# Ten instead of eight units of the shared expert ahead of the routed groups of a mixture-of-experts stage

## What was changed

`FIRST` is the number of shared units that stand ahead of the groups in the list of units. It goes from 8 to 10, so that 6 instead of 8 are left for behind the groups. Every engine's program follows the same list. Since VectorE adds a chunk of routed results behind each of the first six late shared units, it now does so behind all six that are left.

```diff
@@ -1246,7 +1246,7 @@
     HC = EH // P
     WIDE = 2 * P
     UNITS = TOKENS // WIDE
-    FIRST = UNITS // 2
+    FIRST = UNITS * 5 // 8
     RING = 3
     HELD = 4
     ROW = D + 2
```

## What the kernel has to compute

```python
flat = hidden.reshape(T, d)                       # 4096 x 256
router_probs = jax.nn.softmax(flat @ router_w + router_b, axis=-1)
topk_probs, topk_idx = jax.lax.top_k(router_probs, 2)
weights = jnp.zeros_like(router_probs).at[jnp.arange(T)[:, None], topk_idx].add(topk_probs)
sh = jax.nn.gelu(flat @ sw1 + sb1, approximate=False)          # 256 -> 512
shared_out = sh @ sw2 + sb2                                    # 512 -> 256
h1 = jax.nn.gelu(jnp.einsum('td,edh->teh', flat, rw1) + rb1[None], approximate=False)
expert_out = jnp.einsum('teh,ehd->ted', h1, rw2) + rb2[None]
mixed = jnp.einsum('ted,te->td', expert_out, weights)
return shared_out + mixed
```

## The kernel as it stood

| What | us |
|---|---|
| median of 3 runs (lowest, highest) | 3418.54 (3409.83, 3421.42) |
| the profiled execution's own time | 3415.74 |
| its span in the trace | 3413.9 |
| TensorE (PE) busy | 2674.2 (78%) |
| VectorE (DVE) busy | 2361.4 (69%) |
| ScalarE (ACT) busy | 1713.4 (50%) |
| GpSimd (POOL) busy | 479.5 (14%) |

### Its profile

The page is one execution under the profiler, slowest core; times in us unless marked ns, Lnnn a source line. Parts: engine busy times, 40 slices in busy tenths (PEclk is TensorE's granted clock), DMA queues, the critical chain, the costliest instruction groups (busy, mean ns, idle before and its releaser), DMA issues. The chain is left out here.

```text
span 3413.9 us, 50652 instructions
## 1 busy us (share of the span) xinstructions
PE 2674.2 (78%) x12743; PEld 1585.1 (46%) x12880; DVE 2361.4 (69%) x8033; ACT 1713.4 (50%) x4263; POOL 479.5 (14%) x641
## 2 busy tenths in 40 slices
PE   5776577877777877777777775689989689868999
PEld 3454233333333333333333333568878556645665
DVE  3544899999999999999999985411212877884342
ACT  2221887888888888878888870112212210101221
POOL 3111000000000000000000000063563024420000
PEclk9776687888888888888888987579999789988999
DMA  1222310110111111111011103134654100000000
GB/s 25 93 80 93 62 49 27 47 49 25 49 31 43 44 30 49 41 33 47 27 49 41 26 11 111 36 138 148 207 176 156 67 1 1 1 29 7 13 13 19
DMA packets 131770, 186.87 MB, mean 55 GB/s; under 512 B 23851, under 2 KB 100098, under 8 KB 126355
## 3 DMA queue, kind: packets, MB, share of 16 engines
q1 hardware_dynamic: 118019, 125.14, 12.5%
q0 software_dynamic: 13456, 58.89, 5.1%
HBM read 126.92 MB, written 68.32 MB: 57 GB/s over the span
## 5 line engine op out<-in xcount | busy, mean ns | idle before, releaser
L705 ACT ACTIVATE sgn<-X,nthr 128x512 bf16<-128x512 f32 x1024 | 723.0, 707 | 109.2 <-DVE nthr L902 107.5
L569 PE MATMUL psS_at<-k_ring,q_ring 128*128 (+1 forms) x959 | 418.7, 489 | 231.1 <-DVE Z L1013 117.4
L569 PEld LDWEIGHTS psS_at<-k_ring,q_ring 128*128 (+1 forms) x1024 | 105.8, 108 | 641.9 <-issue 551.5
L712 ACT ACTIVATE PT<-psT_at 128x512 f32<-128x512 f32 x512 | 289.9, 589 | 186.3 <-PE psT_at L621 179.6
L705 ACT ACTIVATE sgn<-X,thr 128x512 bf16<-128x512 f32 x512 | 363.1, 712 | 14.0 <-DVE X L813 12.4
L813 DVE TENSOR_SCALAR_CACHE_REDUCE X<-psS_at 128x512 f32<-128x512 f32 x512 | 336.6, 686 | 42.9 <-PE psS_at L569 28.9
L806 DVE TENSOR_SCALAR_CACHE_REDUCE M<-X,thr 128x512 bf16<-128x512 f32 x512 | 359.7, 741 | 0.0
L597 PE MATMUL psS_at<-M,push 128*128 128x512 bf16 x512 | 223.5, 437 | 128.3 <-DVE Z L973 127.9
L615 PE MATMUL psT_at<-turn,Z 128*128 128x128 bf16 x2048 | 244.2, 254 | 39.8 <-ACT PT L712 20.1
L615 PEld LDWEIGHTS psT_at<-turn,Z 128*128 128x128 bf16 x2048 | 187.4, 116 | 166.6 <-issue 80.4
L618 PE MATMUL psT_at<-maxT,pick 24*128 24x128 bf16 x2048 | 237.2, 246 | 0.0
(11 more groups left out here) (360 smaller groups left out, 4956.4 us busy)
## 6 DMA issues: line engine op xcount, KB each, us to landing
q_ring<-q_parts SPq DMA_DIRECT2D x256, 64.0 KB, 2.3
k_ring<-k_parts SPq DMA_DIRECT2D x256, 64.0 KB, 2.2
moe_in<-empty_row SPq DMA_DIRECT2D x32, 314.4 KB
group_rows<-moe_in SPq DMA_DIRECT2D x39, 258.0 KB, 5.2
v_rows<-v_stage SPq DMA_DIRECT2D x8, 1024.0 KB, 4.3
v_now<-v_rows SPq DMA_DIRECT2D x32, 256.0 KB, 3.3
moe_rows<-moe_out SPq DMA_DIRECT2D x8, 1024.0 KB, 8.5
q_parts<-parts SPq DMA_DIRECT2D x16, 384.0 KB, 2.6
```

The source lines that it names most:

```text
L569: return nc.tensor.matmul(psS[:, i, :], flat(ring[0][:, bass.ds(r, 1), i * P:(i + 1) * P]), flat(ring[1][:, bass.ds(r, 1), :]), start=True ...
L705: nc.scalar.activation(sgn[:, 1 if which else 0, ST * u + i, :], X[:, held, ST * u + i, :], ACT.Sign, bias=bias, accum_out=cnt[:, which, S ...
L712: nc.scalar.activation(PT[:, u, j, :], psT[:, j % 2, :], ACT.Exp).then_inc(s["exped"], 1)
```

## On the chip

Change in run time: -0.27%.

| | before | after |
|---|---|---|
| median, us (lowest to highest) | 3417.38 (3409.46 to 3423.87), 20 runs | 3406.37 (3403.86 to 3412.48), 20 runs |
| ratio to before, 95% interval | | 0.9973 (0.9966 to 0.9979) |
| span of the profiled execution, us | 3413.9 | 3404.9 |

The kernel is faster. The ratio says 9.2 us (0.27% of 3417.38), between 7.2 and 11.6; whether that is over 0.3% the interval leaves open. The medians themselves lie 11.0 us apart. Each kernel was traced once.

The account below looks back on a forecast made before the run. TensorE was taken to set the pace except while waiting for rows and at the end, where VectorE closes the stage; 13.8 + 2.2 = 16 us earlier, about 10.5 us gained: 3408 us, 8 times in 10 between 3401 and 3415.

Parts of the forecast that it names:

- Two units into the gap: Before the first group: two shared units, 13.8 us of TensorE work, fill its 14.77 us wait, leaving about 1 us.
- The fast pace behind the gap: Behind TensorE's wait: 16 multiplies at the fast pace save 1.75 us, transposes some 0.45; groups about 2.2 us earlier.
- The first group's rows arrive when they did before: Scatters and load of rows don't depend on the shared units, so the first turn stays at 2306.94 us.
- VectorE hands part of it back: Stage's end: VectorE adds eight chunks with two units fewer to hide them; about 10.5 of 16 us gained.
- The longer rest of TensorE, the way to the other side: Before the next stage: rest some 14 us, not 9, keeps later clock low, for about 3424 us; chance of slower 0.04.

## Afterwards

### Why the prediction was right

The main cause of the gain is that two units of the shared expert, 6.91 us of TensorE each, now run while TensorE would wait for the first group's rows: the wait went from 14.77 to 3.09 us, TensorE's end came 15.0 us earlier in the stage (473.04 to 458.05 us after the first scatter of rows), and the stage became 9.6 us shorter (482.34 to 472.74). That agrees with the 9.2 us (7.2 to 11.6) of the timed runs. What was put forward was 10.5 us in the stage and a total of 3408 us, and 3406.37 was measured. The total was counted from a median of 3 runs, 3418.54; over 20 runs the kernel before took 3417.38. So the gain in the stage is the better test of the prediction than the total.

**Two units into the gap, 13.8 us.** Right as TensorE's gain; what was left of the wait was put too low. About 1 us was to be left and 3.09 was. Of the difference 1.34 us are the rows, which came later (below). The other 0.8 is TensorE, which had finished the shared units 94.98 us after the first scatter, where its time before (81.96) and the 13.8 make 95.8; that costs nothing, as the rows set the end of the wait. With nine units ahead in place of eight the wait fell to 8.35 us, with ten to 3.09, with twelve to nothing. The stage shrank with the wait up to ten (7.0 and 9.6 us), and grew again with twelve, where nothing was left to fill: 477.70 us, 5.0 us more than with ten. Eleven was not tried.

**The fast pace behind the gap, 2.2 us.** Right for the kernel after: the 16 multiplies took 3.62 us in place of 5.37, the four transposes 0.66 in place of 1.12. From the first turn to TensorE's end it was 16.33 us less (376.31 to 359.98), where 13.8 + 2.2 = 16 had been put. But this term isn't sure in every execution: with the additions of the routed chunks left out and ten ahead, the same multiplies took 5.31 us behind a wait of 3.21 us. The traces don't show what decides between the two, so that this term came in full in the traced execution was partly luck.

**The first group's rows arrive when they did before.** This step was off, by a little. The first turn (TensorE's transposes of the first group's rows) came 98.07 us after the first scatter in place of 96.73, 1.34 us later, and that was lost. It more than accounts for the 0.9 us between the 10.5 forecast and the 9.6 measured in the stage: TensorE's time behind the first turn and what VectorE handed back came out some 0.5 us better than forecast. The scatters were issued at the same pace, the last one starting 86.36 us after the first (86.30 before). What came later was their landing: SyncE, which waits for all of them, issued the first load 94.89 us after the first scatter in place of 93.58. The Trainium skill, page Perfetto Trace Analysis, section DMA Instruction — SWDGE (GPSIMD), says that the profiler ends such an instruction when the last descriptor is written, not when the data has moved; the trace agrees: the last scatter's row ends at 2302.49 us and the load that waits for it starts at 2310.03. So the end of such a row doesn't tell when the data is there; the start of what waits for it does.

**VectorE hands part of it back, about 5.5 us.** Right: between TensorE's end and the next stage it was 9.30 us before and 14.69 after, 5.39 more. VectorE must add eight chunks of routed results once the groups are done, 4.1 us each, and had hidden six of them behind late shared units; with six such units left it is behind when the last one is in, and three chunks follow the last unit where two did. The test was to leave out the chunks' additions in both kernels: then two units more ahead brought 12.53 us in the stage in place of 9.60, and from TensorE's end to the next stage it was 4.21 and 5.78 us. So the additions are 3.82 of the 5.39 us; the other 1.57 fit the third chunk's pass of statistics (1.41 us), which was still done. With twelve ahead, VectorE worked on alone for 22.93 us. TensorE ended 3.28 us earlier than with ten, but the groups began 10.85 us later, their results were back later, and VectorE could add the first chunk only 10.51 us later (441.14 in place of 430.63 us after the first scatter). The Trainium skill, page Perfetto Trace Analysis, section Optimization Strategies, advises to work on the engines that block when the matmul engine idles. Its aim is met in front, though by filling the wait and not by shortening it; behind, what the traces show is that TensorE's earlier end is worth only what VectorE lets through.

**The longer rest of TensorE, the way to the other side.** The prediction gave a small chance to a slower kernel, in which the longer rest keeps TensorE's clock low for longer. No such loss came. TensorE rested 17.81 us before the next stage's first transposes in place of 12.41, but what followed took 717.02 us in place of 721.35. The windows of 30 us that begin 60 us behind the next stage's start (columns: busy us and instructions of PE, PEld, DVE, ACT and POOL, granted clock of TensorE, share of the DMA engines, GB/s) show the clock; before:

```profile
2752.50:2782.50 30.00, 29.07 (x101) 17.27 (x99) 12.48 (x14) 7.04 (x19) 1.12 (x1) 0.84 0.01 2
```

and after:

```profile
2747.90:2777.90 30.00, 26.91 (x107) 16.47 (x107) 16.33 (x15) 7.02 (x18) 4.75 (x2) 0.99 0.01 2
```

The granted clock is back at nearly full there, where it was 0.84 before. In the 30 us ahead of these windows it was the other way round, 0.61 before and 0.50 after, with TensorE busy for half of the time in both (14.92 and 15.08 us). The mixing of values by GpSimd, which follows, starts 85.02 us behind the next stage's start in place of 88.85. That was one execution of each. With twelve units ahead the rest was longer still, and what followed took 718.11 us. In all six traces it lay between 715.12 and 721.35 us, in no order of the rest. Whether part of those 4.3 us belongs to the change is open; the timed runs don't need it, as the stage alone accounts for them.

### What to carry to other kernels

Work that depends on nothing is worth its full time where the pacing engine waits, so split it between the waits by their length in the trace, and no further: past the gap it only delays what comes next. But count at the other end who was hiding behind that work: here each unit taken from the tail uncovered work of VectorE (the first cost 1.28 us at the end, the second 4.11), and 15.0 us on TensorE became 9.6 us of time. When runs of one kernel differ by as much as the gain, measure the stage from an event that the change can't move to the barrier behind it; unchanged work ahead of this one differed by up to 7.9 us between the traces (2207.22 to 2215.14), and the stage lengths still agreed with the sums to about 1.5 us. How much a stage varies between executions of the same kernel one trace of each doesn't tell.

### What the runs showed of the hardware

**A clock that falls after the wait.** With ten units ahead, waits of nearly the same length ended differently. The windows of the kernel after (the wait, then the transposes and multiplies; columns as above):

```profile
2310.10:2313.20 3.10, 0.02 (x1) 0.00 (x0) 0.69 (x1) 0.00 (x0) 0.00 (x0) 1.00 0.70 200
2313.20:2320.40 7.20, 7.19 (x36) 6.39 (x37) 0.83 (x3) 1.68 (x4) 0.00 (x0) 1.00 0.25 66
```

and of ten ahead with the additions left out:

```profile
2301.30:2304.50 3.20, 0.04 (x1) 0.00 (x0) 0.69 (x1) 0.00 (x0) 0.00 (x0) 1.00 0.67 193
2304.50:2310.20 5.70, 5.65 (x21) 4.73 (x22) 0.83 (x3) 0.84 (x2) 0.00 (x0) 0.70 0.37 103
2310.20:2320.00 9.80, 9.80 (x49) 8.64 (x48) 1.43 (x4) 2.52 (x6) 0.00 (x0) 1.00 0.10 27
```

In the second the granted clock is 1.00 (2.4 GHz) through the 3.20 us of idle time, and its mean is 0.70 in the 5.70 us of work behind it, so it was at the lower level (1.2 GHz) for part of them. For the first 0.70 us of that work it was still 1.00, and from 2306.5 to 2308.0 us it was 0.50. It fell only when TensorE was already at work again, and cost 1.7 us (5.31 against 3.62).

**Later landings.** From the start of the last scatter to the first load it was 7.28, 7.01 and 7.23 us in the kernels with eight units ahead, with nine, and with eight and no additions, and 8.53, 8.16 and 7.96 us in those with ten, with twelve, and with ten and no additions. So the last DMAs land 0.7 to 1.5 us later in the kernels that do more shared units while these DMAs are on the way. The four loads of weights that GpSimd issues between and behind the last scatters took longer too, 8.0 us before and 8.4 after (medians). These are single executions, and no run separates a cause.
